# A decoder layer with 48 experts: gate-up and y buffers from two to four, and the expert loops written out

## Chip, cores and metric

One Trainium2 chip, one core of it. The metric is the time of one execution of the whole program in microseconds (us); lower is better. The median of three runs of the kernel before is 1104.07 us (1103.13 to 1106.46).

## What is computed

The input `x` is 32 batches of 128 tokens of 512 numbers. Three sublayers follow each other, each added to its input. The third one, the mixture of experts, is where the change lies.

```python
x = x + differential_attention(layernorm(x))      # 8 half heads, RoPE, 4 x 512x512 weights
x = x + cross_attention(layernorm(x), ctx, mask)
x = x + moe(layernorm(x))
# moe, 4096 tokens, 48 kept experts, 8 per token, at most 192 tokens per expert:
xb[e, slot] = token                               # scatter by router
g, u  = split(xb[e] @ gate_up[e].T)               # 192x512 @ 512x384
y     = (silu(g) * u) @ down[e].T                 # 192x192 @ 192x512
final[token] += weight * y                        # tokens come back from 8 experts each
```

## The kernel before

The program is written engine by engine, with semaphores set by hand. It has two phases.

The **attention phase** (to about 690 us) runs over the 32 batches, a batch in six skewed stages ("norm", "project", "attend", "cross", "route", "slots"), one turn per batch. At its end each token's normalised row and its weights stand as records in DRAM (`slot_records`), sorted by expert, and the residual stands in the output `layer_out`. `x_ln`, `xn1` and `qk_rot` serve "norm" and "project"; `probs`, `weighted` and `diff` serve "attend".

The **expert phase** (from about 690 us to the end) runs over the 48 experts. A turn holds three experts in different stages: `turn` (t), `up` (u, one behind) and `down` (d, two behind).

- SP queues the loads, in one order: for expert n the rows (`load_rows`, lines 414 to 422, into `w_raw`), the gate-up weights of expert n+1 (`load_gate_up`, lines 401 to 405), the down weights of n (`load_down`, lines 407 to 413). Each waits until its buffer, one of two, has been read. The wait that SP stands at is that of `load_down(n)`: DVE must have read the down weights of n-2 (`wdn_v`), which it does at the end of the turn. So all loads of a turn leave SP in one burst, just after that point.
- ACT (lines 739 to 779) makes the high parts of the split-precision operands and copies the first 128 rows of an expert's result out of PSUM into `y` (line 642), scaled by the router's weight. Within a turn the order is: gate-up high(t), silu(u), rows high(t), h high(u), y(d), down high(u).
- DVE (lines 1090 to 1151) makes the low parts (line 1088), the products h (lines 1104, 1106) and the other 64 rows of y (line 1130), in a like order.
- PE (lines 1333 to 1372) does the gate-up products of u (line 1337), the transposes of the rows of t (line 1353) and the down products of d (line 1371).
- POOL (lines 609 to 631) adds y to `layer_out` in DRAM by an indirect DMA that accumulates: two instructions for an expert (128 and 64 rows), line 619. Since a token returns from up to eight experts, `add_outputs(d)` first waits until the add of d-1 has landed (semaphores `outputs_added`, `d_add` in the code). **The 48 adds stand in one chain.**

`y` has two buffers (it lies in `qk_both`), so before ACT and DVE write y(d) they wait until the add of d-2 has landed:

```python
if d.back(2).exists():
    act.wait_ge(d_add[d.back(2).parity], moved(d.back(2), 2))
copy(y[:, d.parity, 0, :], ps[:, 4, :], dwn_a, scale=weight_of[d.parity][:, 0:1])
```

Gate-up and down weights of experts 0 and 1 are loaded long before, in the attention phase (`load_experts`, line 424). ACT, DVE, PE and SP have the middle of both phases in hardware loops (`Fori`); the first and the last turns are written out.

Of the kernel before, what the change touches and what calls it, by code (L numbers as in the profile page):

```python
# [17 lines left out]
P = 128  # L18
NB = 32
DM = 512  # L20
KC = DM // P
NH2 = 8
# [18 lines left out]
SPARE = 2 * P  # L41

# [44 lines left out]
def decoder_layer(nc, x, ctx_rows, ctx_t, mask, weights, lambdas, subln, gate, gate_up, down_proj,  # L87
# [9 lines left out]
    with stack:  # L97
# [8 lines left out]

        w_raw = sb("w_raw", [P, 2, KC, DM])
# [28 lines left out]
        x_ln = sb("x_ln", [P, 2, DM])  # L136
# [5 lines left out]
        xn1 = sb("xn1", [P, 2, DM])  # L142
# [4 lines left out]
        qk_rot = sb("qk_rot", [P, 2 * NH2, 2, NF])  # L147
# [8 lines left out]
        weighted = sb("weighted", [P, H, P])  # L156
        diff = sb("diff", [P, H, P])
# [52 lines left out]
        gu_sb = sb("gu_sb", [P, 2, KC, 2 * INTER])  # L210
        dn_both = sb("dn_both", [P, 2, 2 * DM])
# [31 lines left out]
        y = qk_both[:, :].rearrange("p (e h n) -> p e h n", e=2, h=2)  # L243
# [64 lines left out]
        d_gu = [sem("gate_up_loaded0"), sem("gate_up_loaded1")]  # L308
# [74 lines left out]
        def _(sp):  # L383
# [17 lines left out]
            def load_gate_up(e):  # L401
                if e.back(2).exists():
                    sp.wait_ge(wgu_v.sem, wgu_v.after(e.back(2), "low"))
                sp.dma_start(gu_sb[:, e.parity, :, :], gate_up[bass.ds(e.index * P, P), :, :])\
                  .then_inc(d_gu[e.parity], 16)
# [50 lines left out]
            def turn(b):  # L456
# [26 lines left out]
                if b["slots"].is_(2):  # L483
                    load_experts()
            load_x(Batch(0, 0, NB))
# [15 lines left out]
            load_rows(Batch(E // 2 - 1, 0, E))  # L501
            load_gate_up(Batch(E // 2 - 1, 1, E))
            load_down(Batch(E // 2 - 1, 0, E))
            load_rows(Batch(E // 2 - 1, 1, E))
            load_down(Batch(E // 2 - 1, 1, E))
# [4 lines left out]
        def _(pool):  # L510
# [106 lines left out]
            def add_outputs(d, h):  # L617

                pool.indirect_dma_start(  # L619
                    out=out,  # L620
                    out_offset=bass.IndirectOffsetOnAxis(
                        ap=slot_table[0:PART[h], 2 * d.index + h:2 * d.index + h + 1], axis=0),
                    in_=y[0:PART[h], d.parity, h, :], in_offset=None,
                    bounds_check=last_row, oob_is_err=True,
                    compute_op=ALU.add).then_inc(d_add[d.parity], 16)
# [11 lines left out]
        def _(act):  # L637
# [101 lines left out]
            def expert_turn(b):  # L739
                t, u, d = b["turn"], b["up"], b["down"]  # L740
                if t.exists():
                    act.wait_ge(d_gu[t.parity], moved(t, 1))
                    if t.back(2).exists():
                        act.wait_ge(gup_t.sem, gup_t.after(t.back(2), "second"))
                    copy(gu_high[:, t.parity, :, :], gu_sb[:, t.parity, :, :], wgu_a)
# [33 lines left out]
            expert_turns(act, expert_turn)  # L779

        @block.vector
        def _(dve):
# [307 lines left out]
            def expert_turn(b):  # L1090
                t, u, d = b["turn"], b["up"], b["down"]
                if t.exists():
                    dve.wait_ge(wgu_a.sem, wgu_a.after(t, "high"))
                    if t.back(2).exists():
                        dve.wait_ge(gup_t.sem, gup_t.after(t.back(2), "second"))
                    left_by(gu_low[:, t.parity, :, :], gu_sb[:, t.parity, :, :],
                            gu_high[:, t.parity, :, :]).then_inc(wgu_v.sem, 1)
# [27 lines left out]
                if d.exists():  # L1125
                    dve.wait_ge(dwn_t.sem, dwn_t.after(d, "y1"))
                    dve.wait_ge(ffn_w.sem, ffn_w.after(d, "weight"))
                    if d.back(2).exists():
                        dve.wait_ge(d_add[d.back(2).parity], moved(d.back(2), 2))
                    dve.tensor_scalar(y[0:PART[1], d.parity, 1, :], ps[0:PART[1], 5, :],  # L1130
                                      weight_of[d.parity][0:PART[1], 1:2], None, ALU.mult).then_inc(dwn_v.sem, 1)
# [19 lines left out]
            expert_turns(dve, expert_turn)  # L1151
# [275 lines left out]
```

## Time and profile before

| what | before |
|---|---|
| median of three runs | 1104.07 us |
| profiled execution, its own time | 1100.09 us |
| its span (first to last instruction) | 1098.4 us |
| PE busy, DVE busy, ACT busy, POOL busy | 1028.1, 867.9, 619.1, 570.8 us |
| granted TensorE clock, mean | 0.982 |
| chain that ended last: DMA `layer_out` | 24% of the span |

The chain that ended last is the work that the end of the program waited for, followed back step by step. Of the tables below, the windows give for each stretch the busy time of the engines, the granted clock and the share of time in which the core's 16 DMA engines were busy; the timeline gives start and length of an instruction, and in brackets how long its engine stood idle before it and what released it.

### The profile page before, as it was taken

To read this page: it belongs to the slowest core of one execution; us is meant where nothing else is said; L and a number is where in the kernel's file an instruction comes from. 1 tells how busy PE (TensorE), PEld (TensorE's weight loads), DVE (VectorE), ACT (ScalarE), POOL (GpSimd) and SP (SyncE) were. 2 spreads that over 40 slices of the span, in tenths; PEclk is the share of its full clock that TensorE was granted. 3 is DMA by queue.
4 is the path that set the end of the run, shared out by engine and by line. 5 is a ranking of instruction groups with operands and counts; after the bars stand their busy time and mean duration, and the time that the engine had idled before them with its cause. 6 is when DMAs were issued, how large, how long until landed. Compare 5 with 4: busy or idle time off the path is not lost.

```text
span 1098.4 us, 24509 instructions
## 1 busy us (share of the span) xinstructions
PE 1028.1 (94%) x6564; PEld 833.0 (76%) x6564; DVE 867.9 (79%) x2382; ACT 619.1 (56%) x1751; POOL 570.8 (52%) x529
## 2 busy tenths in 40 slices
PE   5999899999999999999999987999999999999992
PEld 4777777878878778778787865888787878778771
DVE  5777788888988888898888865587778787877771
ACT  4555445555455455554555541577676776767661
POOL 2124566666666566666666557434344444434343
PEclk9999999999999999999999999999999999999995
DMA  8999574543313113122131210599999999999974
GB/s 311 368 292 285 175 269 160 203 157 129 128 55 97 48 48 96 48 82 61 48 96 49 75 42 20 158 245 261 247 262 242 263 249 264 237 256 251 255 178 54
DMA packets 94052, 185.72 MB, mean 169 GB/s; under 512 B 24791, under 2 KB 24791, under 8 KB 93504
## 3 DMA queue, kind: packets, MB, share of 16 engines
q1 hardware_dynamic: 62640, 145.10, 41.6%
q0 software_dynamic: 31376, 40.20, 17.6%
q8 instruction: 16, 0.26, 0.1%
q14 instruction: 20, 0.16, 0.0%
HBM read 116.00 MB, written 122.00 MB: 217 GB/s over the span
## 4 chain that ended last, share of the span: by engine, by line
DMA 26%; PE 26%; issue 19%; POOL 13%; DVE 11%; ACT 3%; DVEq 1%; POOLq 0%; SPq 0%; ACTq 0%
DMA layer_out<-qk_both,slot_table 24%; PE ps L1181 12%; POOL slot_records L543 6%; PE ps L1166 5%; DVE qk_both L1001 3%; POOL rstd L554 3%; POOL layer_out L619 3%; PE ps L1171 2%; PE ps L1312 2%; DVE diff L996 1%; PE ps L1208 1%; PE ps L1279 1%; ACT squares L706 1%; DVE st L895 1%; DMA gu_sb<-in_weights 1%
## 5 line engine op out<-in xcount | busy, mean ns | idle before, releaser
L543 POOL DMA_INDIRECT slot_records<-row,slot_idx x256 | 266.1, 1040 | 87.5 <-issue 59.4
L619 POOL DMA_INDIRECT layer_out<-qk_both,slot_table x96 | 163.0, 1698 | 227.3 <-DMA layer_out<-qk_both,slot_table 199.9
L554 POOL TENSOR_TENSOR rstd<-mv,neg_half 128x1 f32<-128x1 f32 x96 | 80.1, 834 | 128.9 <-DVE mv L914 78.7
L1181 PE MATMUL ps<-w_high,xn_high 128*128 128x512 f32 x384 | 114.8, 422 | 0.7 <-ACT xn_high L640 0.7
L675 ACT ACTIVATE probs<-ps,neg_max_s 128x128 f32<-128x128 f32 x256 | 89.9, 378 | 33.7 <-DVE neg_max_s L911 33.7
L1181 PE MATMUL ps<-w_low,xn_high 128*128 128x512 f32 x384 | 108.2, 404 | 0.0
L1181 PE MATMUL ps<-w_high,xn_low 128*128 128x512 f32 x384 | 106.2, 398 | 0.0
L1337 PE MATMUL ps<-w_high 128*128 128x192 f32 x576 | 90.7, 279 | 14.5 <-DVE w_low L1088 14.1
L640 ACT ACTIVATE xn_t<-ps 128x512 f32<-128x512 f32 x64 | 38.3, 599 | 115.9 <-PE ps L1166 115.9
L1337 PEld LDWEIGHTS ps<-w_high 128*128 128x128 f32 x576 | 76.1, 191 | 34.3 <-issue 33.5
L1088 DVE TENSOR_TENSOR w_low<-gu_sb,w_high 128x1536 fp32r<-128x1536 f32 x48 | 84.4, 1758 | 11.7 <-ACT w_high L640 10.3
L1337 PE MATMUL ps<-w_high,w_low 128*128 128x192 f32 x576 | 87.9, 274 | 0.0
L1337 PE MATMUL ps<-w_low,w_high 128*128 128x192 f32 x576 | 87.7, 274 | 0.0
L1371 PE MATMUL ps<-w_high 128*128 128x512 f32 x192 | 81.4, 424 | 3.9 <-DVE w_high L1088 3.7
L1181 PEld LDWEIGHTS ps<-w_low,xn_high 128*128 128x128 f32 x384 | 71.2, 192 | 14.7
L1181 PEld LDWEIGHTS ps<-w_high,xn_low 128*128 128x128 f32 x384 | 69.9, 188 | 13.6
L1371 PE MATMUL ps<-w_high,w_low 128*128 128x512 f32 x192 | 76.2, 397 | 0.0
L1337 PEld LDWEIGHTS ps<-w_high,w_low 128*128 128x128 f32 x576 | 75.9, 192 | 0.0
L1337 PEld LDWEIGHTS ps<-w_low,w_high 128*128 128x128 f32 x576 | 75.9, 192 | 0.0
L1001 DVE TENSOR_TENSOR qk_both<-ps,rope_tab 128x1024 f32<-128x1024 f32 x64 | 75.1, 1215 | 0.2 <-PE ps L1181 0.2
L1181 PEld LDWEIGHTS ps<-w_high,xn_high 128*128 128x128 f32 x384 | 66.9, 193 | 10.6 <-ACT xn_high L640 1.1
L640 ACT ACTIVATE w_high<-gu_sb 128x1536 fp32r<-128x1536 f32 x48 | 70.8, 1476 | 0.0
(164 smaller groups left out, 2431.5 us busy)
## 6 DMA issues: line engine op xcount, KB each, us to landing
gu_sb<-in_gate_up SPq DMA_DIRECT2D x48, 768.0 KB, 6.5
slot_records<-dn_both SPq DMA_DIRECT2D x6, 3366.0 KB, 21.7
w_raw<-slot_records SPq DMA_DIRECT2D x48, 280.5 KB, 4.3
dn_both<-in_down_proj SPq DMA_DIRECT2D x48, 256.0 KB, 4.0
x_ln<-in_x SPq DMA_DIRECT2D x32, 256.0 KB
x_res<-in_x SPq DMA_DIRECT2D x32, 256.0 KB, 3.2
ctx_t_sb<-in_ctx_t SPq DMA_DIRECT2D x32, 256.0 KB
ctx_sb<-in_ctx_rows SPq DMA_DIRECT2D x32, 256.0 KB
```

The costliest lines, as they stand in the source:

```text
L543: pool.indirect_dma_start(out=records, out_offset=bass.IndirectOffsetOnAxis(ap=slot_idx[:, s.parity, k:k + 1], axis=0), in_=row[:, s.parit ...
L554: pool.tensor_tensor(rstd[:, :], mv[:, 1:2], neg_half[:, 0:1], ALU.pow).then_inc(steps.sem, 1)
L619: pool.indirect_dma_start(out=out, out_offset=bass.IndirectOffsetOnAxis(ap=slot_table[0:PART[h], 2 * d.index + h:2 * d.index + h + 1], axi ...
L640: act.activation(dst, src, ACT.Copy).then_inc(steps.sem, 1)
L675: last = act.activation(probs[:, s, h, :], blocks(banks_s[:, s, :])[:, h, :], ACT.Exp, bias=neg_max_s[:, s, h:h + 1], scale=INV_SCALING, a ...
L1001: dve.tensor_tensor(buf[:, :, :, :].rearrange("p g r f -> p (g r) f"), qk, rope_tab[:, i:i + 1, :].to_broadcast([P, 4 * NH2, NF]), ALU.mul ...
L1088: return dve.tensor_tensor(dst, src, high.bitcast(FP32), ALU.subtract)
L1166: last = pe.transpose(blocks(bank)[:, c, :], src(c), ident[:, :])
L1171: last = pe.matmul(dst, left(c), right(c), start=(c == 0), stop=(c == n - 1))
L1181: last = pe.matmul(dst, left[:, c, :], right[:, m, c, :], start=(n == 0 and c == 0), stop=(n == 2 and c == KC - 1))
L1337: last = pe.matmul(dst, left[:, u.parity, k, cols], right[:, u.parity, k, :], start=(n == 0 and k == 0), stop=(n == 2 and k == KC - 1))
L1371: last = pe.matmul(dst, left[0:n, d.parity, 0, part(h)], right[0:n, d.parity, 0, :], start=(i == 0), stop=(i == len(pairs) - 1))
```

## The change

- The gate-up weights get four buffers: the two of `gu_sb` and two more in a tile `early`, which holds `x_ln`, `xn1` and `qk_rot` in the attention phase (`gu_of`). Each has its own semaphore.
- y gets four buffers: two in `qk_both`, two in a tile `softmax_bufs`, which holds `probs`, `weighted` and `diff` before (`y_of`). ACT and DVE wait for the add of d-4 in place of d-2. The adds still wait for each other.
- SP loads the gate-up weights of experts 2 and 3 in the attention phase, once the last batch's project stage is through; afterwards it loads those of n+2 in place of n+1 in the round of expert n. Rows and down weights keep two buffers.
- The expert loops of SP, ACT and DVE are written out. PE's loop stays. The listing of instructions grows from 135 to 329 rows on SP, 333 to 711 on ACT, 834 to 1281 on DVE, 132 to 155 on POOL, and goes from 557 to 555 on PE (1991 to 3031 in all).

```diff
+RING = 4
-        x_ln = sb("x_ln", [P, 2, DM])
+        early = sb("early", [P, 6 * DM])
+        x_ln = early[:, 0:2 * DM].rearrange("p (b n) -> p b n", b=2)
...
-        probs = sb("probs", [P, 2, H, P])
+        softmax_bufs = sb("softmax_bufs", [P, 4 * DM])
+        probs = softmax_bufs[:, 0:2 * DM].rearrange("p (s h n) -> p s h n", s=2, h=H)
...
         gu_sb = sb("gu_sb", [P, 2, KC, 2 * INTER])
+        gu_late = early[:, :].rearrange("p (e c n) -> p e c n", e=2, c=KC)
+        def gu_of(e):
+            n = e.index % RING
+            return gu_sb[:, n, :, :] if n < 2 else gu_late[:, n - 2, :, :]
...
-        y = qk_both[:, :].rearrange("p (e h n) -> p e h n", e=2, h=2)
+        y_pairs = [t[:, :].rearrange("p (e h n) -> p e h n", e=2, h=2) for t in (qk_both, softmax_bufs)]
+        def y_of(e, h):
+            return y_pairs[e.index % 4 // 2][0:PART[h], e.parity, h, :]
...
+        def written_out(turn):
+            for n in range(2 * EPAIRS):
+                turn({k: Batch(n // 2, n % 2 - s, E) for k, s in ESKEW.items()})
...
             def load_gate_up(e):
-                if e.back(2).exists():
-                    sp.wait_ge(wgu_v.sem, wgu_v.after(e.back(2), "low"))
+                if e.back(RING).exists():
+                    sp.wait_ge(wgu_v.sem, wgu_v.after(e.back(RING), "low"))
...
                 if b["slots"].is_(2):
                     load_experts()
+                if b["project"].is_(NB):
+                    sp.wait_ge(prj_t.sem, prj_t.after(b["project"].back(1), "kT"))
+                    load_gate_up(Batch(1, 0, E))
+                    load_gate_up(Batch(1, 1, E))
...
-            load_gate_up(Batch(1, 0, E))
-            with sp.Fori(1, E // 2 - 1) as pair:
-                for off in range(2):
-                    load_rows(Batch(pair, off, E))
-                    load_gate_up(Batch(pair, off + 1, E))
-                    load_down(Batch(pair, off, E))
...
+            for n in range(2, E):
+                load_rows(Batch(n // 2, n % 2, E))
+                if n + 2 < E:
+                    load_gate_up(Batch((n + 2) // 2, n % 2, E))
+                load_down(Batch(n // 2, n % 2, E))
...
-                    if d.back(2).exists():
-                        act.wait_ge(d_add[d.back(2).parity], moved(d.back(2), 2))
-                    copy(y[:, d.parity, 0, :], ps[:, 4, :], dwn_a, scale=weight_of[d.parity][:, 0:1])
+                    if d.back(4).exists():
+                        act.wait_ge(d_add[d.back(4).parity], moved(d.back(4), 2))
+                    copy(y_of(d, 0), ps[:, 4, :], dwn_a, scale=weight_of[d.parity][:, 0:1])
...
-            expert_turns(act, expert_turn)
+            written_out(expert_turn)
...
-                    if d.back(2).exists():
-                        dve.wait_ge(d_add[d.back(2).parity], moved(d.back(2), 2))
+                    if d.back(4).exists():
+                        dve.wait_ge(d_add[d.back(4).parity], moved(d.back(4), 2))
...
-            expert_turns(dve, expert_turn)
+            written_out(expert_turn)
```

SP's queue at the start of the expert phase, before. `w_raw<-slot_records` are the rows, two DMAs for an expert; the first two pairs are experts 0 and 1, the loop begins with expert 2:

```order
L460 DMA layer_out<-x 128x512 x2
L419 DMA w_raw<-slot_records 128x561
L421 DMA w_raw<-slot_records 64x561
L419 DMA w_raw<-slot_records 128x561
L421 DMA w_raw<-slot_records 64x561
L404 DMA gu_sb<-in_gate_up 128x1536
L496 UNCONDITIONAL_BRANCH
```

The same place in the change. `early<-in_gate_up` are the gate-up weights of experts 2 and 3:

```order
L422 DMA early<-in_gate_up 128x1536
L422 DMA early<-in_gate_up 128x1536
L478 DMA layer_out<-x 128x512 x2
L437 DMA w_raw<-slot_records 128x561
L439 DMA w_raw<-slot_records 64x561
L437 DMA w_raw<-slot_records 128x561
L439 DMA w_raw<-slot_records 64x561
L437 DMA w_raw<-slot_records 128x561
L439 DMA w_raw<-slot_records 64x561
L422 DMA gu_sb<-in_gate_up 128x1536
L428 DMA dn_both<-in_down_proj 128x512
```

The gate-up load of expert 2, which stood behind the rows of experts 0 and 1, now stands ahead of the last two stores of the attention phase, with that of expert 3; from there on each gate-up load is one expert further ahead.

ACT at the end of a turn in the loop, before, with the semaphores waited for in brackets (`outputs_added` are the landed adds):

```order
L771 ISA [waits rows_vector_kept,down_tensor]
L642 ACTIVATE qk_both<-ps,weight_even 128x512 [waits outputs_added0]
L640 ACTIVATE w_high<-dn_both 128x512 [waits down_tensor,down_loaded1]
L640 ACTIVATE w_high<-dn_both 64x512
L367 REGISTER_ALU
L367 COMPARE_AND_BRANCH
```

The same in the change, for an expert whose y lies in the new pair of buffers:

```order
L659 ACTIVATE softmax_bufs<-ps,weight_even 128x512 [waits outputs_added0,rows_vector_kept,down_tensor]
L657 ACTIVATE w_high<-dn_both 128x512 [waits down_tensor,down_loaded1]
L657 ACTIVATE w_high<-dn_both 64x512
L657 ACTIVATE w_high<-early 128x1536 [waits gate_up_tensor,gate_up_loaded2]
```

The order of ACT's work is the same; the value of `outputs_added` that it waits for is that of two adds earlier, and the loop's register and branch instructions are gone.

## Rows read from the trace of the kernel before

**Rows 1.** Busy share of the DMA engines, 40 slices of the span.
```profile
DMA  8999574543313113122131210599999999999974
```

**Rows 2.** Windows: engines busy in each stretch, granted clock, DMA share, GB/s.
```profile
core 0: us, PE busy (x) PEld busy (x) DVE busy (x) ACT busy (x) POOL busy (x), PEclk, DMA share, GB/s
660.00:680.00 20.00, 15.14 (x74) 10.89 (x73) 12.50 (x53) 3.41 (x8) 13.74 (x15) 1.00 0.06 14
700.00:720.00 20.00, 20.00 (x150) 17.53 (x150) 15.11 (x31) 14.23 (x31) 3.23 (x2) 1.00 0.83 236
800.00:850.00 50.00, 47.77 (x343) 39.83 (x341) 39.88 (x77) 35.03 (x71) 21.82 (x13) 1.00 0.99 249
1050.00:1080.00 30.00, 25.06 (x162) 20.55 (x163) 18.77 (x38) 15.94 (x33) 13.76 (x8) 0.92 0.67 134
```

**Rows 3.** DMA queues and issues, 750 to 1050 us (MB, share of 16 engines).
```profile
q1 hardware_dynamic: 22309, 60.83, 65.3%
q0 software_dynamic: 8500, 14.94, 34.0%
...
gu_sb<-in_gate_up SPq DMA_DIRECT2D x38, 768.0 KB, 6.5
```

**Rows 4.** Waits, 750 to 1050 us: total us, times, longest us.
```profile
POOL layer_out L619 <- DMA layer_out<-qk_both,slot_table: 161.3, 38, 5.3
ACT qk_both L642 <- DMA layer_out<-qk_both,slot_table: 58.5, 38, 2.7
...
DVE qk_both L1130 <- DMA layer_out<-qk_both,slot_table: 28.4, 38, 1.9
...
PE ps L1337 <- DVE w_low L1088: 12.1, 24, 1.3
```

**Rows 5.** Timeline of PE: first gate-up products of a turn, three turns apart.
```profile
719.84 0.59 PE L1337 MATMUL ps<-w_high 128*128 128x192 f32 x4
...
741.85 0.59 PE L1337 MATMUL ps<-w_high 128*128 128x192 f32 x4
```

**Rows 6.** Timeline of POOL: first instruction of the adds 0 to 3.
```profile
712.56 1.57 POOL L619 DMA_INDIRECT layer_out<-qk_both,slot_table  x1 [12.70 <-ACT qk_both L642]
...
720.57 2.26 POOL L619 DMA_INDIRECT layer_out<-qk_both,slot_table  x1 [4.47 <-DMA layer_out<-qk_both,slot_table]
...
733.30 1.53 POOL L619 DMA_INDIRECT layer_out<-qk_both,slot_table  x1 [7.99 <-DMA layer_out<-qk_both,slot_table]
...
742.20 1.55 POOL L619 DMA_INDIRECT layer_out<-qk_both,slot_table  x1 [4.74 <-DMA layer_out<-qk_both,slot_table]
```

**Rows 7.** Timeline of POOL: first instruction of the adds 43 to 47.
```profile
1059.91 1.55 POOL L619 DMA_INDIRECT layer_out<-qk_both,slot_table  x1 [4.02 <-DMA layer_out<-qk_both,slot_table]
...
1067.75 1.55 POOL L619 DMA_INDIRECT layer_out<-qk_both,slot_table  x1 [4.13 <-DMA layer_out<-qk_both,slot_table]
...
1074.12 1.55 POOL L619 DMA_INDIRECT layer_out<-qk_both,slot_table  x1 [2.58 <-DMA layer_out<-qk_both,slot_table]
...
1080.33 1.55 POOL L619 DMA_INDIRECT layer_out<-qk_both,slot_table  x1 [2.43 <-DMA layer_out<-qk_both,slot_table]
...
1086.85 1.55 POOL L619 DMA_INDIRECT layer_out<-qk_both,slot_table  x1 [3.23 <-DMA layer_out<-qk_both,slot_table]
```

**Rows 8.** Timeline of SP: gate-up load of expert 2, the last gate-up load, the last load.
```profile
701.11 0.34 SPq L404 DMA_DIRECT2D gu_sb<-in_gate_up  x1
...
1048.24 0.58 SPq L404 DMA_DIRECT2D gu_sb<-in_gate_up  x1
...
1062.72 0.47 SPq L412 DMA_DIRECT2D dn_both<-in_down_proj  x1
```

**Rows 9.** DMA queues of the whole span: instruction fetch (packets, MB, share).
```profile
q8 instruction: 16, 0.26, 0.1%
q14 instruction: 20, 0.16, 0.0%
```

**Rows 10.** Groups of instructions, 750 to 1050 us: ACT's first of a turn.
```profile
L640 ACT ACTIVATE w_high<-gu_sb 128x1536 fp32r<-128x1536 f32 x38 | 56.1, 1475 | 0.0
```

More of the change, by code:

```diff
@@ L102, in sem, with blocks_of @@
             return stack.enter_context(nc.semaphore(name))
+        def blocks_of(flat):
+            return flat.rearrange("p (h n) -> p h n", n=P)
         w_raw = sb("w_raw", [P, 2, KC, DM])
@@ L141, in decoder_layer @@
         shift1 = sb("shift1", [P, 1])
-        xn1 = sb("xn1", [P, 2, DM])
+        xn1 = early[:, 2 * DM:4 * DM].rearrange("p (b n) -> p b n", b=2)
         xn1_high = sb("xn1_high", [P, KC, P], FP32R)
@@ L146, in decoder_layer @@
         qk_sin = qk_both[:, 2 * DM:4 * DM].rearrange("p (g r f) -> p g r f", r=2, f=NF)
-        qk_rot = sb("qk_rot", [P, 2 * NH2, 2, NF])
+        qk_rot = early[:, 4 * DM:6 * DM].rearrange("p (g r f) -> p g r f", r=2, f=NF)
         q_t = sb("q_t", [P, H, P])
@@ L152, in decoder_layer @@
         neg_max_s = sb("neg_max_s", [P, 2, H])
-        probs = sb("probs", [P, 2, H, P])
+        softmax_bufs = sb("softmax_bufs", [P, 4 * DM])
+        probs = softmax_bufs[:, 0:2 * DM].rearrange("p (s h n) -> p s h n", s=2, h=H)
         prob_sum = sb("prob_sum", [P, 2, H])
         coef = sb("coef", [P, 2, H])
-        weighted = sb("weighted", [P, H, P])
-        diff = sb("diff", [P, H, P])
+        weighted = blocks_of(softmax_bufs[:, 2 * DM:3 * DM])
+        diff = blocks_of(softmax_bufs[:, 3 * DM:4 * DM])
         diff_t = sb("diff_t", [P, H, P])
@@ L307, in decoder_layer @@
         slt_v = Steps(sem("slots_vector"), "wsum winv fits weights addr key slot8 slots token")
-        d_gu = [sem("gate_up_loaded0"), sem("gate_up_loaded1")]
+        d_gu = [sem(f"gate_up_loaded{n}") for n in range(RING)]
         d_dn = [sem("down_loaded0"), sem("down_loaded1")]
@@ L401, in load_gate_up @@
             def load_gate_up(e):
-                if e.back(2).exists():
-                    sp.wait_ge(wgu_v.sem, wgu_v.after(e.back(2), "low"))
-                sp.dma_start(gu_sb[:, e.parity, :, :], gate_up[bass.ds(e.index * P, P), :, :])\
-                  .then_inc(d_gu[e.parity], 16)
+                if e.back(RING).exists():
+                    sp.wait_ge(wgu_v.sem, wgu_v.after(e.back(RING), "low"))
+                sp.dma_start(gu_of(e), gate_up[e.index * P:(e.index + 1) * P, :, :])\
+                  .then_inc(d_gu[e.index % RING], 16)
             def load_down(e):
@@ L622, in add_outputs @@
                         ap=slot_table[0:PART[h], 2 * d.index + h:2 * d.index + h + 1], axis=0),
-                    in_=y[0:PART[h], d.parity, h, :], in_offset=None,
+                    in_=y_of(d, h), in_offset=None,
                     bounds_check=last_row, oob_is_err=True,
@@ L741, in expert_turn @@
                 if t.exists():
-                    act.wait_ge(d_gu[t.parity], moved(t, 1))
+                    act.wait_ge(d_gu[t.index % RING], 16 * (t.index // RING + 1))
                     if t.back(2).exists():
                         act.wait_ge(gup_t.sem, gup_t.after(t.back(2), "second"))
-                    copy(gu_high[:, t.parity, :, :], gu_sb[:, t.parity, :, :], wgu_a)
+                    copy(gu_high[:, t.parity, :, :], gu_of(t), wgu_a)
                 if u.exists():
@@ L1095, in expert_turn @@
                         dve.wait_ge(gup_t.sem, gup_t.after(t.back(2), "second"))
-                    left_by(gu_low[:, t.parity, :, :], gu_sb[:, t.parity, :, :],
+                    left_by(gu_low[:, t.parity, :, :], gu_of(t),
                             gu_high[:, t.parity, :, :]).then_inc(wgu_v.sem, 1)
@@ L1127, in expert_turn @@
                     dve.wait_ge(ffn_w.sem, ffn_w.after(d, "weight"))
[L1128 to L1130 removed]
+                    if d.back(4).exists():
+                        dve.wait_ge(d_add[d.back(4).parity], moved(d.back(4), 2))
+                    dve.tensor_scalar(y_of(d, 1), ps[0:PART[1], 5, :],
                                       weight_of[d.parity][0:PART[1], 1:2], None, ALU.mult).then_inc(dwn_v.sem, 1)
```

5 lines of the change are left out of this document (removed).

## The prediction

> **What bounds the kernel now.** The slices of the span come first: the DMA engines are busy for 90% or more of every slice of the expert phase, and idle for most of the attention phase [rows 1]. The windows say it finer: a DMA share of 0.99 from 800 to 850 us, 0.06 from 660 to 680 us, 0.67 once the loads run out [rows 2]. Next come the waits of the middle of the expert phase, 38 experts in 300 us. POOL waits 161.3 us for its own adds, 38 times: each add waits for the one before it to land, so the chain of adds has no slack. ACT waits 58.5 us and DVE 28.4 us for the same adds, because y has two buffers, and PE then waits 12.1 us for DVE [rows 4]. So it is not PE that sets the pace, although it is busy for 47.77 of 50 us [rows 2]: the adds do, and they share the DMA engines with the loads.
>
> The timeline of POOL gives the adds three paces, from which all that follows is worked out.
>
> - **Alone.** After the last load (issued at 1062.72 us [rows 8]) add 44 begins at 1067.75 and add 47 at 1086.85 us: three periods of 6.37 us [rows 7].
> - **Locked.** Add 3 begins at 742.20 us [rows 6], add 43 at 1059.91 us [rows 7]: 40 periods of 7.94 us. Here y's two buffers hold the compute to the adds' pace.
> - **Free.** From 719.84 to 741.85 us PE does three turns of 7.34 us, not yet held back [rows 5]. Adds 0 to 3 begin at 712.56, 720.57, 733.30 and 742.20 us: 9.88 us on average [rows 6]. When compute, and with it the loads, run faster, the adds run slower.
>
> That third reading is the one that matters here: until about 742 us the adds fell behind the compute, and only the second buffer stopped it.
>
> **Part one: four y buffers.** They remove ACT's and DVE's wait, so compute runs at 7.34 us a turn again, but nothing in the add chain gets shorter: the adds still wait for each other. What the adds' pace becomes follows from the loads. The loads of one expert take 65.3% of 300 us for 38 experts, 5.16 us of all DMA engines [rows 3]. Locked adds are 7.94 - 6.37 = 1.57 us slower than lone ones, so 5.16 - 1.57 = 3.59 us of the loads fit into the time in which a lone add leaves the engines free (POOL's issue, the landing), and the rest delays the add. With compute free, F / 7.34 experts' loads fall into an add's period F, so F = 6.37 + 5.16 F / 7.34 - 3.59, which gives F = 2.78 / 0.297 = 9.4 us. The nearest rows measured are the 9.88 us of the free stretch; the locked 7.94 us is the lower bound. I take 9.4, which stands nearer to the measured free pace, a stretch that held one unusually long period of 12.73 us.
>
> So compute pulls ahead until the two new buffers are full too: n adds with n x 9.4 = (n + 2) x 7.34, n = 7.1. These cost 7.1 x (9.4 - 7.94) = +10.4 us. Then everything is locked as before, at 7.94 us, only with the compute and the loads two experts further ahead of the adds. At the end the loads therefore run out with two more adds outstanding, which run alone: 2 x (6.37 - 7.94) = -3.1 us. The sum is **+7.3 us**. In other words, two adds are moved out of a time in which loads fill their gaps into a tail in which the DMA engines stand idle in them. With F = 9.88 the sum is 5.8 x 1.94 - 3.1 = +8.1; with F = 8.5 it is +4.0; with F = 7.94 it is -3.1.
>
> **Part two: gate-up weights earlier.** Two loads leave the expert phase for a stretch with a DMA share of 0.06 [rows 2], where they cost nothing: POOL's scatters there wait for DVE, not for the DMA engines, and SP's wait for the last keys has been met a turn earlier. If that idle cover were gone, they would cost what they save. A gate-up load is 768 KB of 60.83 / 38 = 1.60 MB, 49% of 5.16 us: 2.5 us [rows 3]. Of the two, one is expert 2's load, issued at 701.11 us [rows 8], ahead of the first add and in a stretch where the engines still idle for 17% of 20 us, 3.4 us [rows 2]; it is worth between nothing and 2.5 us, and I take the middle, 1.3. The other shows at the end, where gate-up loads stop one expert earlier. The last such load goes out at 1048.24 us [rows 8]; add 43's period after it, without one, still takes 7.84 us in place of 7.94 [rows 7], 0.1 us, with 2.5 us as the other bound. Sum: **-1.4 us**, bounds 0 and -5.0.
>
> In the steady stretch the further gate-up buffers change nothing: ACT never waits there for a gate-up load (0.0 us before 38 copies [rows 10]), and rows and down weights, which SP queues in the same order with two buffers each, stay as close as they were.
>
> **Part three: loops written out.** No branch is on the path: ACT's first copy of a turn stands at 0.0 us idle [rows 10], and SP stands at a wait for DVE anyway. So there is nothing to gain. New instructions have to be fetched: 36 packets fetched a listing of 1991 rows, so 3031 rows want 18.8 packets more; at 0.1% of 16 x 1098.4 us for 16 packets [rows 9] one takes 1.1 us of one engine. Spread over 16 saturated engines that is 20.7 / 16 = **+1.3 us**; the bounds are nothing, if all of it falls into gaps, and 20.7 us, if every packet delays an add by its whole length.
>
> The Trainium skill ("Runtime: NRT & Kernel Launch", Instruction fetch mechanics) speaks the other way: straight code is prefetched block by block and the cost mostly hidden, while a taken branch out of the window stalls, so it favours writing loops out. By it this part would be 0 or a gain, and the sum +5.9 us or less; the stall it names does not show in the 0.0 us of [rows 10].
>
> **The sum.** +7.3 - 1.4 + 1.3 = +7.2 us. The profiled execution took 1100.09 us and would take 1107.3 us; it lay 3.98 us below the median of the runs, 1104.07 us, which becomes 1111 us. A change of 0.3%, 3.3 us, is about what a measurement of this kernel can tell from none.
>
> **Rivals.**
>
> - *Faster: the adds hold their pace.* If DMA engines can serve a free compute without slowing the adds (F at the locked 7.94), two adds go to the lone pace and two loads are gone: -3.1 - 5.0, 1096 us. It decides where F falls below 8.1, where 14.68 (F - 7.94) / (F - 7.34) meets the 3.1 us of the tail. For it: a busy share is not a proof that no more fits. Against it: 8.01, 12.73 and 8.90 us in the only free stretch of the trace, two of three well above 8.1 [rows 6]. Chance 0.20.
> - *No change: the new buffers stay empty.* Rows and down weights have two buffers as before; if their loads, queued behind the adds' traffic, come late enough, they hold the compute at the adds' pace in place of y, and no lead is built up. Then only parts two and three remain, -0.1 us: 1104 us. Against it: in the free stretch PE ran three turns at 7.34 us on the same two buffers [rows 5]. Chance 0.20.
> - *Slower by fetching.* Every fetched packet falls into an add: 1104 + 7.3 - 1.4 + 20.7 = 1131 us. Against it: 16 engines share them. Chance 0.05.
>
> **How the numbers follow.** The forecast, adds slowed until four buffers are full, has 0.55; some 0.03 of it ends below +3.3 us (F under 8.5). Slower by over 0.3% is 0.52 + 0.05 = 0.57, within 0.3% 0.20 + 0.03 = 0.23, faster 0.20. The range reaches from the faster rival's 1096 us to 1118 us, the forecast's 1111 with F = 9.88 (+0.8) and some 6 us of the fetch bound; beyond it lie most of the third rival and some of the forecast's and the first rival's edges. The forecast's own range is 1107 to 1114 us.
>
> **What would show it.** Right: POOL's adds at more than 8.5 us from 742 us on for some seven or eight periods, PE turns at 7.34 us meanwhile; ACT's wait for the adds gone until about 810 us and then back at some 1.5 us a turn (58.5 / 38); the last load issued while about six adds are outstanding, where it is four now, and some five lone periods at the end. The gate-up load of expert 2 stands near 650 us. Wrong: adds at 7.9 us or less while PE turns take 7.34 us; waits of ACT for the adds that never return; PE or ACT waiting for rows or down weights; idle time of ACT or DVE put down to nothing in the profile, which would be the fetching.

## The result and the profile after

| what | before | after |
|---|---|---|
| median of the runs compared (10 each) | 1104.18 us | 1121.6 us (1112.15 to 1126.66) |
| ratio, 95% interval | | 1.0149 [1.0119, 1.0179] |
| profiled execution, its span | 1100.09, 1098.4 us | 1121.93, 1120.2 us |

The change makes the kernel slower by 17.4 us by the medians, 16.5 us by the ratio. The forecast was +7 us, in a range that ended at 1118 us: the sign came out, the size did not, and the time lies outside the range.

The page of the changed kernel: busy DMA engines in 40 slices, then its DMA queues (packets, MB, share of 16 engines).

```profile
DMA  8999564535231121211212121899999999999854
...
q8 instruction: 16, 0.26, 0.1%
q14 instruction: 33, 0.27, 0.1%
```

The expert phase is as full as before [rows 1]. Thirteen more packets of instructions are fetched [rows 9]. The windows of the changed kernel:

```profile
800.00:850.00 50.00, 49.09 (x365) 42.74 (x363) 38.90 (x77) 34.84 (x71) 18.88 (x12) 1.00 0.97 260
900.00:950.00 50.00, 44.28 (x314) 36.56 (x314) 37.14 (x72) 31.16 (x65) 20.21 (x12) 1.00 0.96 236
1050.00:1080.00 30.00, 26.90 (x199) 23.08 (x200) 21.83 (x44) 18.03 (x37) 13.01 (x8) 1.00 0.69 154
```

and the one of before that stands beside the second:

```profile
900.00:950.00 50.00, 46.99 (x340) 39.51 (x340) 38.85 (x74) 34.51 (x70) 21.68 (x13) 1.00 0.98 249
```

Two stretches differ. From 800 to 850 us PE is busier than before (49.09 against 47.77 us) and the engines move 260 in place of 249 GB/s [rows 2]: compute runs free. From 900 to 950 us PE is busy for 44.28 us, before for 46.99, although the DMA share is still 0.96. The DMA engines are nearly as busy as before and move 236 in place of 249 GB/s; nothing in the forecast says so.

The timeline of POOL gives the pace, by the first instruction of adds 0, 3, 13, 41, 42 and 47:

```profile
713.04 1.57 POOL L636 DMA_INDIRECT layer_out<-qk_both,slot_table  x1 [12.78 <-ACT qk_both L659]
...
742.30 1.56 POOL L636 DMA_INDIRECT layer_out<-softmax_bufs,slot_table  x1 [5.69 <-ACT qk_both L659]
...
830.69 1.55 POOL L636 DMA_INDIRECT layer_out<-qk_both,slot_table  x1 [4.85 <-DMA layer_out<-qk_both,slot_table]
...
1069.37 1.55 POOL L636 DMA_INDIRECT layer_out<-qk_both,slot_table  x1 [4.82 <-DMA layer_out<-qk_both,slot_table]
...
1076.95 1.55 POOL L636 DMA_INDIRECT layer_out<-softmax_bufs,slot_table  x1 [3.79 <-DMA layer_out<-qk_both,slot_table]
...
1108.71 1.55 POOL L636 DMA_INDIRECT layer_out<-softmax_bufs,slot_table  x1 [3.01 <-DMA layer_out<-softmax_bufs,slot_table]
```

From add 0 to add 47 it is 395.67 us, against 374.29 us before [rows 6, 7]. These 21.4 us (more than the 17.4 of the medians, since the profiled execution of before lay 4.1 us below its median) come out of three stretches:

- **Free,** adds 3 to 13: ten more periods, of 8.84 us, where before they were locked at 7.94: +9.0 us.
- **Locked,** adds 13 to 41: 28 periods of 8.52 us, against 7.94: +16.3 us. This is the part that was not forecast.
- **Alone,** adds 42 to 47: five periods of 6.35 us where there were three: two of them 1.59 us shorter, -3.2 us.

The rest, three periods at the start and one between the stretches, gives -0.7 us.

ACT's copies into y show where the free stretch ends (in brackets the idle time before a copy and what ended it):

```profile
830.53 0.69 ACT L659 ACTIVATE qk_both<-ps,weight_even 128x512 f32<-128x512 f32 x1 [1.14 <-PE ps L1388]
839.33 0.69 ACT L659 ACTIVATE qk_both<-ps,weight_odd 128x512 f32<-128x512 f32 x1 [2.47 <-DMA layer_out<-qk_both,slot_table]
```

Until 830 us ACT waits for PE, from 839 us on for an add again. Meanwhile PE's turns, three of whose starts follow, are 7.34 us long, as in [rows 5]:

```profile
742.32 0.59 PE L1354 MATMUL ps<-w_high 128*128 128x192 f32 x4
...
749.67 0.58 PE L1354 MATMUL ps<-w_high 128*128 128x192 f32 x4
...
757.00 0.59 PE L1354 MATMUL ps<-w_high 128*128 128x192 f32 x4
```

What changed in the locked stretch is seen on SP. One burst of loads in the changed kernel:

```profile
1021.24 0.33 SPq L428 DMA_DIRECT2D dn_both<-in_down_proj  x1
1021.61 0.50 SPq L430 DMA_DIRECT2D dn_both<-in_down_proj  x1
1022.21 0.53 SPq L437 DMA_DIRECT2D w_raw<-slot_records  x1
1022.78 0.45 SPq L439 DMA_DIRECT2D w_raw<-slot_records  x1
1023.27 0.58 SPq L422 DMA_DIRECT2D gu_sb<-in_gate_up  x1
```

and one of before:

```profile
902.77 0.33 SPq L410 DMA_DIRECT2D dn_both<-in_down_proj  x1
903.29 0.47 SPq L412 DMA_DIRECT2D dn_both<-in_down_proj  x1
904.38 0.34 SPq L419 DMA_DIRECT2D w_raw<-slot_records  x1
904.92 0.48 SPq L421 DMA_DIRECT2D w_raw<-slot_records  x1
905.62 0.42 SPq L404 DMA_DIRECT2D gu_sb<-in_gate_up  x1
```

From its first issue to its last the burst takes 2.03 us, where it took 2.85. In the loop of before every second burst takes 2.85 us and the others 2.58; over the adds 20 to 39 the median is 2.72 us before and 2.03 us after. The loop's own instructions had spread it: the trace of before has two register instructions in front of each load, and the branch in every second burst. In the burst shown, in front of the load of line 419 (duration in ns, start in us):

```profile
L496 SPq ALU_OP  x1: 37/37/37, 903.8 to 903.8; - x1
L496 SPq COMPARE_BRANCH  x1: 45/45/45, 903.9 to 903.9; - x1
...
L419 SPq FUSED_REGOPS  x1: 51/51/51, 904.2 to 904.2; - x1
L419 SPq MOVE w_raw<-slot_records x1: 29/29/29, 904.3 to 904.3; - x1
```

These loads meet the second half of an add, which POOL issues 1.86 us after the first. The queues' shares of the DMA engines in one microsecond, 4.0 to 5.0 us after an add began (q0 carries POOL's adds, q1 SP's loads), before (904.2 to 905.2 us):

```profile
q0 software_dynamic: 34, 0.05, 56.0%
q1 hardware_dynamic: 97, 0.18, 55.0%
```

and after (1022.73 to 1023.73 us):

```profile
q1 hardware_dynamic: 91, 0.18, 97.4%
q0 software_dynamic: 16, 0.01, 8.2%
```

In that microsecond the add had an even share before and next to nothing after. These are two single turns, and single turns scatter. The mean share of q0 there over the adds 20 to 39, each packet of the trace's DMA records counted for the part of it that lies inside the microsecond, is 0.37 before (single turns 0.29 to 0.53) and 0.21 after (0.03 to 0.29).

### The profile page after: what moved, and what is told of

It reads as the page before. It is cut to its first block, busy times and chain, and to the rows that moved or that the text cites. A ratio compares the mean times of both kernels' runs of the same rounds, so it can differ in the third digit from the quotient of the medians.

```text
span 1120.2 us, 23054 instructions
## 1 busy us (share of the span) xinstructions
PE 1027.2 (92%) x6564; PEld 834.5 (74%) x6564; DVE 865.7 (77%) x2382; ACT 614.0 (55%) x1751; POOL 572.9 (51%) x529
## 3 DMA queue, kind: packets, MB, share of 16 engines
q0 software_dynamic: 31376, 40.20, 17.4%
## 4 chain that ended last, share of the span: by engine, by line
PE 35%; issue 25%; POOL 19%; DVE 10%; DMA 6%; ACT 3%; DVEq 1%; POOLq 0%; SPq 0%; ACTq 0%
PE ps L1198 12%; POOL layer_out L636 9%; POOL slot_records L560 6%; PE ps L1354 6%; PE ps L1183 5%; PE ps L1388 4%; DVE qk_both L1018 3%; POOL rstd L571 3%; PE ps L1188 2%; PE ps L1329 2%; DMA layer_out<-softmax_bufs,slot_table 2%; DMA layer_out<-qk_both,slot_table 2%; PE ps L1370 1%; DVE softmax_bufs L1013 1%; PE ps L1225 1%
## 5 line engine op out<-in xcount | busy, mean ns | idle before, releaser
L636 POOL DMA_INDIRECT layer_out<-qk_both,slot_table x48 | 84.3, 1756 | 125.8 <-DMA layer_out<-qk_both,slot_table 56.9
L636 POOL DMA_INDIRECT layer_out<-softmax_bufs,slot_table x48 | 80.8, 1683 | 120.8 <-DMA layer_out<-qk_both,slot_table 58.9
L692 ACT ACTIVATE softmax_bufs<-ps,neg_max_s 128x128 f32<-128x128 f32 x256 | 89.9, 377 | 33.7 <-DVE neg_max_s L928 33.7
L1183 PEld LDWEIGHTS ps<-ident,early 128*128 128x128 f32 x384 | 42.5, 143 | 44.9 <-issue 18.6
```

The source lines that it names most:

```text
L636: pool.indirect_dma_start(out=out, out_offset=bass.IndirectOffsetOnAxis(ap=slot_table[0:PART[h], 2 * d.index + h:2 * d.index + h + 1], axi ...
L692: last = act.activation(probs[:, s, h, :], blocks(banks_s[:, s, :])[:, h, :], ACT.Exp, bias=neg_max_s[:, s, h:h + 1], scale=INV_SCALING, a ...
L1183: last = pe.transpose(blocks(bank)[:, c, :], src(c), ident[:, :])
```

## Experiments

The **theory** formed from this: the change is slower by two separate effects, the forecast's lead of the compute over the adds, and SP's loads leaving in a denser burst, just ahead of the second half of an add. **Rivals:** fetching of the longer code; the loads' addresses as constants in place of registers; the buffers themselves. Each run was compared with runs of the kernel before on the same chip; "locked" is the mean period of adds 20 to 40 of its one profiled execution, 7.95 us before. That execution was the fastest of four for e1, the slowest of four for e4 and the slowest of ten for e2 and e8, so a tenth of a microsecond in it says little.

### One part at a time

**e1_sp_written_out.** The kernel before, with SP's loop alone written out.

```diff
-            with sp.Fori(1, E // 2 - 1) as pair:
-                for off in range(2):
-                    load_rows(Batch(pair, off, E))
-                    load_gate_up(Batch(pair, off + 1, E))
-                    load_down(Batch(pair, off, E))
...
+            for n in range(2, E):
+                load_rows(Batch(n // 2, n % 2, E))
+                if n + 1 < E:
+                    load_gate_up(Batch((n + 1) // 2, (n + 1) % 2, E))
+                load_down(Batch(n // 2, n % 2, E))
```

> The kernel before with nothing changed but SP's expert loop written out (two gate-up and two y buffers, same order of loads). Theory A, the denser burst: written out, the five loads of a turn leave SP within 2.0 us (1021.24 to 1023.27 in the changed kernel) in place of 2.9 us (902.77 to 905.62 before), stand in front of the second half of an add, and lengthen the locked period of the adds from 7.94 to about 8.5 us; 40 locked periods then cost 40 x 0.58 = +23 us, 1127 us. Theory B, the longer lead: the locked period grows only where y has four buffers; 1104 us, period 7.9 us. Theory C, fetching of ACT's and DVE's written-out code: 1104 us here too. Theory D, gate-up loads two experts ahead: 1104 us.

Measured: 1115.82 us, ratio 1.0092 [1.0063, 1.0121], locked 8.24 us. No buffer is changed and the kernel loses some 10 us: the direction is the theory's, the size about half of what was expected. Its burst:

```profile
902.56 0.33 SPq L410 DMA_DIRECT2D dn_both<-in_down_proj  x1
...
904.80 0.38 SPq L404 DMA_DIRECT2D gu_sb<-in_gate_up  x1
```

It takes 2.24 us; the median of the adds 20 to 39 is 2.35 us, between the two kernels (2.72 and 2.03 us), and the period too lies between theirs (7.95 and 8.54 us).

**e2_act_dve_written_out.** The kernel before, with the loops of ACT and DVE written out.

```diff
-            expert_turns(act, expert_turn)
+            written_out(expert_turn)
...
-            expert_turns(dve, expert_turn)
+            written_out(expert_turn)
```

> The kernel before with ACT's and DVE's expert loops written out, SP's loop kept, two buffers each. Theory A, the denser burst of SP: 1104 us, locked period 7.9 us, since SP's loads leave as before. Theory C, fetching: ACT and DVE account for most of the added listing, so most of the unexplained 0.58 us per locked period shows here, 1115 to 1127 us. Theories B and D: 1104 us.

Measured: 1109.28 us, ratio 1.0020 [0.9998, 1.0043], locked 8.05 us. Its queue of fetched instructions:

```profile
q14 instruction: 32, 0.25, 0.1%
```

So nearly all of the change's extra packets are here, and with them the kernel is 0.2% slower, which can't be told from nothing. Fetching falls as the cause of the large part.

**e3_y_four_gate_two.** e2 with four y buffers as in the change; the gate-up weights keep two and SP its loop. ACT's side of the edit (DVE's is alike):

```diff
-                    if d.back(2).exists():
-                        act.wait_ge(d_add[d.back(2).parity], moved(d.back(2), 2))
-                    copy(y[:, d.parity, 0, :], ps[:, 4, :], dwn_a, scale=weight_of[d.parity][:, 0:1])
+                    if d.back(4).exists():
+                        act.wait_ge(d_add[d.back(4).parity], moved(d.back(4), 2))
+                    copy(y_of(d, 0), ps[:, 4, :], dwn_a, scale=weight_of[d.parity][:, 0:1])
```

> Four y buffers with ACT and DVE written out, but gate-up weights in two buffers and SP's loop as before. Theory A: only the lead of two more adds is left: some 10 free periods at 8.8 us in place of 7.94 (+9), two more lone periods (-3), locked period 7.9 us; 1110 us. Theory B: the locked period is 8.5 us as in the changed kernel, 1121 us. Theory D: 1110 us.

Measured: 1111.61 us, ratio 1.0056 [1.0033, 1.0080]; adds 3 to 13 at 8.92 us, locked 8.13 us. By the ratios it is 0.36% slower than e2, 4.0 us for the lead, where the prediction has +7.3.

**e4_y_ring_two.** The changed kernel with the y buffers back to two.

```diff
-            return y_pairs[e.index % 4 // 2][0:PART[h], e.parity, h, :]
+            return y_pairs[0][0:PART[h], e.parity, h, :]
...
-                    if d.back(4).exists():
-                        act.wait_ge(d_add[d.back(4).parity], moved(d.back(4), 2))
+                    if d.back(2).exists():
+                        act.wait_ge(d_add[d.back(2).parity], moved(d.back(2), 2))
```

> The changed kernel with two y buffers again (in qk_both): four gate-up buffers, the early loads and all loops written out stay. Theory A: no longer lead, but the dense burst: locked period about 8.5 us from add 3 on, 40 x 0.58 = +23 us less up to 2 us for the early gate-up loads, 1125 us. Theory B: 1103 us, locked period 7.9 us. Theory D: 1120 us or more, and then the run with SP alone written out stays at 1104 us.

Measured: 1121.67 us, ratio 1.0129 [1.0101, 1.0157], locked 8.64 us. The loss stays nearly whole (1.29% of 1.49%) without the new y buffers: they are not what makes most of it.

**e5_sp_loop_kept.** The changed kernel with SP's loads in a hardware loop over four experts; all buffers stay as in the change.

```diff
-            for n in range(2, E):
-                load_rows(Batch(n // 2, n % 2, E))
-                if n + 2 < E:
-                    load_gate_up(Batch((n + 2) // 2, n % 2, E))
-                load_down(Batch(n // 2, n % 2, E))
...
+            with sp.Fori(1, E // 4 - 1) as four:
+                for off in range(4):
+                    loads(four * 2, off)
```

> The changed kernel with SP's loads in a hardware loop again (four experts a trip), so that they leave at the old spacing; four gate-up and four y buffers, ACT and DVE written out. Theory A, the spacing of the burst: the written-out SP cost about 10 us in the run of it alone, so this goes from 1121 to 1111 us, with a locked period near 8.1 us and the gate-up load some 5.3 us after the add's start. Theory E, four gate-up buffers cost on their own: 1116 us or more, locked period 8.4 us or more at the old spacing.

Measured: 1113.06 us, ratio 1.0055 [1.0036, 1.0074], locked 8.04 us. Undoing SP's written-out loop gives back most of the loss: 0.94% of the change's 1.49%, as much as e1 lost by it (0.92%). Beside e3, 1.0056, no effect of the four gate-up buffers is seen, within some 3 us either way.

### Spacing or addresses

**e6_sp_paced.** e1 with pauses (increments of an unused semaphore) on SP between its loads, so that the written-out burst is about as spread as the loop's.

```diff
+            def pause(n):
+                for _ in range(n):
+                    sp.sem_inc(s_pause, 1)
...
+                if e.index >= 2:
+                    pause(3)
                 sp.dma_start(dn2_sb[:, e.parity, :], down_proj[bass.ds(e.index * INTER + P, INTER - P), :])\
...
+                pause(7)
                 load_rows(Batch(n // 2, n % 2, E))
                 if n + 1 < E:
+                    pause(4)
                     load_gate_up(Batch((n + 1) // 2, (n + 1) % 2, E))
```

> The run with SP alone written out, plus 14 semaphore increments on SP between the loads of a turn, so that written-out loads leave at about the spacing of the loop. Theory A, the spacing: back to 1106 us and a locked period of 7.9 to 8.0 us. Rival F, it is the form of the loads (constant in place of register addresses): stays at 1116 us and 8.2 us whatever the spacing.

Measured: 1103.98 us, ratio 0.9986 [0.9961, 1.0012], locked 8.06 us. The same written-out code with the same constant addresses is as fast as the kernel before once its loads are spread again:

```profile
897.80 0.33 SPq L415 DMA_DIRECT2D dn_both<-in_down_proj  x1
...
900.53 0.33 SPq L405 DMA_DIRECT2D gu_sb<-in_gate_up  x1
```

2.73 us from first to last. With e1 this shows that the spacing of the loads costs the time, not how their addresses are formed.

### The burst put behind the add

If the burst hurts because it meets the add, it should do no harm behind it.

**e7_burst_after_add.** e1, with a mark that POOL sets after it has issued the second half of an add; SP's burst for expert n also waits until add n-4 is marked.

```diff
+                if e.back(4).exists():
+                    sp.wait_ge(s_queued, e.index - 3)
                 sp.dma_start(dn_sb[:, e.parity, :], down_proj[bass.ds(e.index * INTER, P), :])\
...
                 add_outputs(d, 1)
+                pool.memset(mark[:, e:e + 1], 0.0).then_inc(s_queued, 1)
```

> SP alone written out, and the whole burst of a turn (down weights first) waits until POOL has issued the second half of the add that is under way (a mark by POOL behind it). Theory A says that the burst delays the second half of the add by queueing ahead of it: with the burst behind it the add lands like a lone one, some 6.4 us after its start, and the loads fall into the next add's first half instead; the locked period goes below the 8.2 us of the run without the wait, to 7.8 to 8.0 us, 1100 to 1107 us. Rival G, the adds are slowed by the amount of the loads alone, wherever they stand: 8.2 us, 1116 us.

Measured: 1091.26 us (1089.38 to 1092.55), ratio 0.9870 [0.9834, 0.9906], locked 7.77 us: faster than both kernels, with the same dense burst that cost e1 10 us. POOL in one turn of it:

```profile
903.93 1.56 POOL L618 DMA_INDIRECT layer_out<-qk_both,slot_table  x1 [4.22 <-DMA layer_out<-qk_both,slot_table]
905.80 1.83 POOL L618 DMA_INDIRECT layer_out<-qk_both,slot_table  x1 [0.30 <-issue]
907.14 0.53 POOL L634 MEMSET mark<- 1x1 f32 x1
```

SP in the same turn:

```profile
907.75 0.33 SPq L414 DMA_DIRECT2D dn_both<-in_down_proj  x1
...
909.81 0.58 SPq L406 DMA_DIRECT2D gu_sb<-in_gate_up  x1
```

The first load leaves 3.82 us after the add began, after the mark; in e1 the median is 2.43 us. And the queues in the microsecond from 907.93 to 908.93 us, 4.0 to 5.0 us after the add began:

```profile
q0 software_dynamic: 100, 0.19, 113.8%
q1 hardware_dynamic: 7, 0.01, 3.2%
```

Now the add has the engines to itself (packets overlap in the record, so that a share can exceed 100%); over adds 20 to 39 the mean share of q0 there is 0.92.

**e8_rows_after_add.** e7 with the down loads let go as in e1; only rows and gate-up weights wait for the mark.

```diff
-                if e.back(4).exists():
-                    sp.wait_ge(s_queued, e.index - 3)
                 sp.dma_start(dn_sb[:, e.parity, :], down_proj[bass.ds(e.index * INTER, P), :])\
...
+                if n > 4:
+                    sp.wait_ge(s_queued, n - 4)
                 load_rows(Batch(n // 2, n % 2, E))
```

> As the run before, but only rows and gate-up weights wait for the second half of the add; the down weights leave before it, as in the kernel before. Theory A: near the kernel before, locked period 7.9 to 8.0 us, 1104 to 1108 us. Rival G: 1116 us.

Measured: 1110.01 us, ratio 1.0035 [1.0016, 1.0053], locked 8.33 us. A miss: 1104 to 1108 us and a period of 7.9 to 8.0 were expected. It is 0.57% faster than e1, but 1.65% slower than e7. In its profiled execution the down loads go first, as in e1, the rows leave 3.77 us after the add's start at the median (3.39 in e1), and the gate-up load as early as in e1 (4.7 to 4.8 us). e7's gain comes only with the whole burst held, the down loads with it; the mark on POOL, which both runs have, is not what gains.

### The same with the change's buffers

**e9_changed_burst_after_add.** The changed kernel with e7's mark and wait.

```diff
+                if e.back(4).exists():
+                    sp.wait_ge(s_queued, e.index - 3)
                 sp.dma_start(dn_sb[:, e.parity, :], down_proj[bass.ds(e.index * INTER, P), :])\
...
                 add_outputs(d, 1)
+                pool.memset(mark[:, e:e + 1], 0.0).then_inc(s_queued, 1)
```

> The changed kernel, with the burst of a turn waiting until POOL has issued the second half of the add of four experts back. That wait also keeps loads and compute from running further ahead of the adds than in the kernel before, so the two new y buffers stay unused. Theory A (spacing and place of the burst) and the cost of the lead: both go, locked period 7.8 us and no more than four lone adds at the end; 1088 to 1093 us, like the run of SP alone with this wait. Rival H, the four gate-up buffers or ACT's and DVE's written-out code slow the adds whatever the place of the burst: 1100 us or more.

Measured: 1099.4 us, ratio 0.9960 [0.9932, 0.9988]. A mark and a wait in each turn take 1.9%, some 21 us, off the changed kernel, but by the ratios it stays 0.9%, some 10 us, above e7: a miss for the 1088 to 1093 us expected, and close to Rival H's 1100 us. Its waits, 750 to 1050 us (total us, times, longest us):

```profile
PE ps L1375 <- DMA w_raw<-slot_records: 12.5, 16, 3.0
```

ACT's wait for the adds is absent in this stretch; PE waits for rows in its place. With the loads tied to add n-4 the compute doesn't lead far enough to fill four y buffers; by these waits it is the held loads that hold it.

**e10_y_two_gate_four_after_add.** e9 with two y buffers.

```diff
-            return y_pairs[e.index % 4 // 2][0:PART[h], e.parity, h, :]
+            return y_pairs[0][0:PART[h], e.parity, h, :]
...
-                    if d.back(4).exists():
-                        act.wait_ge(d_add[d.back(4).parity], moved(d.back(4), 2))
+                    if d.back(2).exists():
+                        act.wait_ge(d_add[d.back(2).parity], moved(d.back(2), 2))
```

> As the run before, with y in two buffers again: it tells what the y buffers are worth where the burst is placed well. Theory A with the lead's cost: the same within 3 us of the run before, 1088 to 1093 us. If the y buffers free the compute: 3 us or more slower than the run before. Rival H: 1100 us or more.

Measured: 1090.8 us (1088.3 to 1094.74), ratio 0.9881 [0.9845, 0.9917], as fast as e7. Two y buffers are better than four by 8.6 us here; both sides of the expectation missed that, since equal within 3 us and slower by 3 us or more were on record. Rival H falls: this kernel has the four gate-up buffers and ACT's and DVE's written-out code, and loses nothing by them. PE's wait for rows in the same stretch is short:

```profile
PE ps L1375 <- DMA w_raw<-slot_records: 3.5, 8, 0.9
```

**e11_lead_kept_after_add.** e9 with the loads tied to add n-6 in place of n-4, so that the lead can build up.

```diff
-                if e.back(4).exists():
-                    sp.wait_ge(s_queued, e.index - 3)
+                if e.back(6).exists():
+                    sp.wait_ge(s_queued, e.index - 5)
```

> The changed kernel with the burst waiting for the second half of the add of six experts back: in the locked stretch that is the add under way, so the burst is placed as in the run with four back, but compute and loads may run two adds ahead. The price of the lead alone, as the prediction worked it out: two more lone adds at the end and some free periods above the locked one, +4 to +7 us against the run with four back, 1094 to 1099 us. Rival I, the lead costs nothing once the burst is placed well: the same as the run with four back within 3 us.

Measured: 1097.59 us, ratio 0.9938 [0.9918, 0.9959]. Against e9, as the expectation has it, the +4 to +7 us of the lead are missed (-1.8 us), but e9 is no clean base, having another loss in their place. Against e10, whose burst is placed as well and which has no lead, it is +6.8 us. The adds 3, 13, 41 and 47 of e11:

```profile
744.48 1.56 POOL L640 DMA_INDIRECT layer_out<-softmax_bufs,slot_table  x1 [4.39 <-ACT qk_both L664]
...
832.12 1.56 POOL L640 DMA_INDIRECT layer_out<-qk_both,slot_table  x1 [3.96 <-DMA layer_out<-qk_both,slot_table]
...
1045.04 1.74 POOL L640 DMA_INDIRECT layer_out<-qk_both,slot_table  x1 [2.58 <-DMA layer_out<-qk_both,slot_table]
...
1084.24 1.56 POOL L640 DMA_INDIRECT layer_out<-softmax_bufs,slot_table  x1 [2.85 <-DMA layer_out<-softmax_bufs,slot_table]
```

and of e10:

```profile
744.19 1.67 POOL L640 DMA_INDIRECT layer_out<-qk_both,slot_table  x1 [4.96 <-DMA layer_out<-qk_both,slot_table]
...
822.51 1.56 POOL L640 DMA_INDIRECT layer_out<-qk_both,slot_table  x1 [5.98 <-DMA layer_out<-qk_both,slot_table]
...
1036.66 1.56 POOL L640 DMA_INDIRECT layer_out<-qk_both,slot_table  x1 [3.43 <-DMA layer_out<-qk_both,slot_table]
...
1078.38 1.56 POOL L640 DMA_INDIRECT layer_out<-qk_both,slot_table  x1 [2.98 <-DMA layer_out<-qk_both,slot_table]
```

Adds 3 to 13 take 87.64 us with the lead and 78.32 without, +9.3; adds 13 to 41 take 212.92 and 214.15, the same pace; adds 41 to 47 take 39.20 and 41.72, -2.5. This is the forecast's trade, lost at the start and partly won back at the end, with little else in it.

## Why the prediction was right and wrong

**The mechanism of part one was right.** Four y buffers gave ten free adds at 8.84 us; ACT's wait for the adds was gone until 830 us and back at 839; the last load left at 1072.25 us, after add 41, with six adds to come; five adds ran alone. The forecast had 7.1 adds at 9.4 us. Its own rule, 14.68 / (F - 7.34), gives 9.8 adds for the F of 8.84 that was measured, so the pace was over-sized and the count under-sized, and it is luck that the two errors nearly cancel: 9.8 x 0.90 - 3.1 = +5.7 us, against +7.3 on record. Runs put the lead at +4.0 us (e3 against e2) and +6.8 us (e11 against e10). In the changed kernel itself it is worth less, 0.2% between the ratios of e4 and the change, whose intervals overlap: there a free add costs little more than the 8.52 us of a locked one.

**Part two is not seen.** The early loads stand at 649.06 us, as forecast, but no gain shows: the first add begins at 713.04 us, before at 712.56 [rows 6], and e5 and e3, with four and two gate-up buffers, have ratios of 1.0055 and 1.0056. The term of -1.4 us measured 0, with an uncertainty of some 3 us.

**The step that failed** is in part three, "SP stands at a wait for DVE anyway. So there is nothing to gain", and with it part one's "Then everything is locked as before, at 7.94 us". Part three asked what the loop cost SP in waiting time, and priced the written-out code by its fetches alone. SP does stand at that wait; but what it issues after the wait goes to engines that are full, and there it counts when a load leaves. The written-out loop issues the same five loads closer together, the last of them 0.5 us (e1) and 0.7 us (the change) sooner after an add's start at the median, and the locked period goes from 7.95 to 8.24 us (e1) and 8.54 us (the change). The term measured +0.92%, 10.2 us, for SP (e1; 0.94% in the changed kernel, by e5) and +0.20%, 2.2 us, for ACT and DVE, 12.4 us in all, against +1.3. With +4.0 and 0 for parts one and two that makes 16.4 us, where the ratio has 16.5; the four numbers come from different kernels, so the close fit is partly luck. In the two profiled executions the loss stands in the 28 locked periods, 16.3 us. That the time moved the way that was forecast is in part luck as well: the largest part of the loss has a cause that the forecast priced at +1.3 us.

Two readings of the prediction were loose, and neither moves its sum by more than a microsecond. In [rows 1] twelve of the expert phase's fifteen slices are at 90% or more, not every one. And the 1.1 us of a fetched packet come from a share rounded to 0.1%, beside which the 20 packets of the other queue show 0.0% [rows 9].

The rule of the Trainium skill ("Runtime: NRT & Kernel Launch", Instruction fetch mechanics) that straight code is prefetched with its cost mostly hidden fits e2, where written-out loops cost 0.2%, not told from nothing, with 32 packets in place of 20. Its advice to prefer such code does not fit e1: the loop that it would remove did this kernel a service, by spreading the loads.

**Why a denser burst delays the add** is shown in part. Spread out (e6), or held until the add is issued (e7, e10), it does no harm, and the add's share of the engines moves with it: in the microsecond looked at q0 has 0.21 in the change, 0.23 in e1, 0.29 in e6, 0.37 before and 0.92 in e7, with locked periods of 8.54, 8.24, 8.06, 7.95 and 7.77 us. How a DMA engine picks between the two queues was not measured. The Trainium skill ("DMA: Bandwidth & Descriptors", Queues, rings and completion order) says that each engine takes turns between queues that have work, a packet at a time. The 56.0 and 55.0% in the turn of before would fit that; the 97.4 and 8.2% in the turn of after would not, unless the add's packets were not yet there to be taken, which no run here tells.

**The rivals.** Faster fell: the free adds ran at 8.84 us, above the 8.1 from which that rival decides. No change fell as well, since the new buffers did fill. Slower by fetching, at 1131 us, named a cause that e2 rules out for the large part. A rival with the written-out SP loop in it was missing.

**Open.** Why e9 is 8.6 us slower than e10. Its adds 13 to 41 (817.06 to 1038.58 us) take 7.91 us each, e10's 7.65, and in this stretch its bursts begin anywhere from 3.4 to 5.2 us after an add (e10: 3.4 to 3.9); that PE's wait for rows (12.5 us, in e10 3.5) is the cause was not tried by itself. Open too is why the locked period is longer in the change (8.54 us) than in e1 (8.24 us): its burst is denser, but it differs in more than that.

## What to carry to other kernels

When a chain of transfers sets the pace and shares the engines with other loads, more buffers for its producer shorten nothing in it: price the lead as time moved from a stretch with gaps into a full one. Look at when a queue's transfers leave relative to the critical one, not only at whether the issuing engine waits: here the same five loads, written out, cost 10 us (e1) or gained 14 us (e7) by leaving a little earlier or later. One wait that lets the critical transfer be issued first was worth 1.3%; none of the new buffers brought a gain.

## What the hardware showed that was not expected

- The hardware loop on the issuing engine acted as a throttle: its register and branch instructions spread five loads over 2.72 us at the median; written out they take 2.35 us (e1) and 2.03 us (the change), with locked periods of 7.95, 8.24 and 8.54 us. Density alone doesn't set the period: behind the add, 2.02 us go with 7.77 us (e7).
- From 900 to 950 us the DMA engines moved 236 GB/s in the change, at a busy share of 0.96, 249 GB/s before, at 0.98, and 259 GB/s in e7, at 1.03: a share near 1 doesn't tell how much they move.
